# Layer statistics inside the expert layers, and biases by TensorE and unread leading products in a recurrence

### Which function is being tuned?

```python
x = x + _L0_gnn_ref(_layernorm(x), adj, ...)      # graph powers
x = x + _L0_ffn_ref(_layernorm(x), ...)           # 16 experts, top 2, "glu"
x = x + _L1_gnn_ref(_layernorm(x), adj, ...)      # graph convolutions by groups
x = x + _L1_ffn_ref(_layernorm(x), ...)           # 8 experts, top 1, "top1"
x = x + _L2_gnn_ref(_layernorm(x), adj, ...)      # the recurrence
x = x + _L2_ffn_ref(_layernorm(x), ...)           # 8 experts, top 2, "top2"
x = x + _L3_gnn_ref(_layernorm(x), adj, ...)      # attention
x = x + _L3_ffn_ref(_layernorm(x), ...)           # slices and state space

def _layernorm(x, axis=-1, eps=1e-05):
    m = jnp.mean(x, axis=axis, keepdims=True)
    v = jnp.var(x, axis=axis, keepdims=True)
    return (x - m) / jnp.sqrt(v + eps)

def step(h, i):                                   # in _L2_gnn_ref, 256 times
    x = jnp.take(h_e, i, axis=1)
    row = jnp.take(norm_adjT, i, axis=1)
    x_par = jnp.einsum('bj,bjd->bd', row, h)
    iou = x @ W_ioux.T + b_ioux + x_par @ W_iouh.T + b_iouh
    r, z = jnp.split(iou, 2, axis=1)
    r, z = (jax.nn.sigmoid(r), jax.nn.sigmoid(z))
    hc = jnp.tanh(x @ W_coux.T + b_coux + x_par * r @ W_couh.T + b_couh)
    h_new = z * x_par + (1.0 - z) * hc
    h = jax.lax.dynamic_update_slice(h, h_new[:, None, :], (0, i, 0))
    return (h, None)
```

### What was edited?

The three expert layers no longer follow a statistics stage, nor are they followed by one. Inside the layer VectorE takes the moments, variance and reciprocal of part p just before it normalises part p, and ScalarE takes the roots between its copies; the statistics for the next layer come at the end of the layer from moments that are kept while the rows are added. The late adjacency load of "top1" is cut into 16 pieces, two behind each of the first eight row loads of part 2. In the recurrence the bias columns of the three activations are gone: a product of one row (bias as weights, ones as the moving side) adds the bias of a group of four nodes to the PSUM tile. In the fourth step of a group two such products stand in the place of one unread product, and a third is added at its end. 14 unread products stand in front of the first step, ahead of the wait for the weights.

```diff
--- before.py
+++ after.py
@@ -368,6 +368,7 @@
 GROUPS_ROUTED = TILES // ROUTED
 RING = 8
 UC = UP // P
+LATE_PIECES = 16
 
 
 def expert_block(nc, core, name, w_up, w_down, gate_w, gate_b, b_up=None, b_down=None, top=2, capacity=None, guard=False, room=None, late=None):
@@ -395,6 +396,8 @@
         def y(t):
             return y_all[t // each_holds][:, t % each_holds, :]
 
+        half_gap = st.sb("half_gap", [P, TILES])
+        root = st.sb("root", [P, TILES])
         y_t = [st.sb(f"y_t{s}", [P, ROUTED * P]) for s in range(2)]
         upto = st.sb("minus_behind", [P, P])
         number_i = st.sb("expert_number_int", [P, E], mybir.dt.int32)
@@ -444,6 +447,7 @@
         y_ready, y_t_ps, y_t_ready, logits_ps, picked, counted, exp_in, exp_out, slots_ready, table_ready = [st.sem(n) for n in (
             "y_ready", "y_t_transposed", "y_t_ready", "logits_product", "chosen_ready", "counts_ready", "exp_input_ready", "exp_ready",
             "slots_ready", "expert_table_ready")]
+        parts_done, variance, rooted = [st.sem(n) for n in ("parts_done", "variance_ready", "root_ready")]
         sent = [st.sem(f"part_sent{p}") for p in range(len(PARTS))]
         g_loaded = [st.sem(f"rows_loaded{k}") for k in range(2)]
         stored = [st.sem(f"out_stored{k}") for k in range(2)]
@@ -478,11 +482,13 @@
                     for p in range(len(PARTS)):
                         if 2 * m == Q0[p]:
                             sp.wait_ge(sent[p], 16 * top * PARTS[p])
-                            if late and p + 1 == len(PARTS):
-                                late(sp)
                     if m >= 2:
                         sp.wait_ge(g_t_ps, 2 * m - 2)
                     sp.dma_start(g[m % 2][:], core.sorted_in[2 * m * P:(2 * m + 2) * P, :].rearrange("(t p) d -> p t d", p=P)).then_inc(g_loaded[m % 2], 16)
+                    piece = 2 * (m - Q0[-1] // 2)
+                    if late and 0 <= piece < LATE_PIECES:
+                        late(sp, piece)
+                        late(sp, piece + 1)
 
                 def store(m):
                     sp.wait_ge(o_ready, 2 * m + 2)
@@ -649,9 +655,18 @@
                                                         bias=bu[:, bass.ds(expert[n] * UC + c, 1)])
                         last.then_inc(hid_ready, 1)
 
-                for n in range(FIRST_GROUP[2]):
+                def root_of(k, a, b):
+                    act.wait_ge(variance, k + 1)
+                    nc.scalar.activation(root[:, a:b], root[:, a:b], ACT.Sqrt).then_inc(rooted, 1)
+
+                root_of(0, 0, STARTS[1])
+                for n in range(4):
+                    keep_y_t(n)
+                root_of(1, STARTS[1], STARTS[2])
+                for n in range(4, FIRST_GROUP[2]):
                     keep_y_t(n)
                 exp_of(0)
+                root_of(2, STARTS[2], TILES)
                 for n in range(FIRST_GROUP[2], GROUPS_ROUTED):
                     keep_y_t(n)
                 exp_of(1)
@@ -674,6 +689,7 @@
                             copy_w(n + 2)
                     if n + 1 < QT:
                         gate(n + 1)
+                root_of(3, 0, TILES)
 
             @block.vector
             def _(dve):
@@ -682,7 +698,30 @@
                 tokens = lambda a, n: a.unsqueeze(1).to_broadcast([P, n, E])
                 each = lambda a, n: a.unsqueeze(2).to_broadcast([P, n, E])
 
+                def variance_of(a, b):
+                    mean, even, odd = core.mean[:, a:b], core.parts[:, a:b, 0:3], core.parts[:, a:b, 3:6]
+                    mine.step(v.tensor_tensor(mean, even[:, :, 1], odd[:, :, 1], ALU.add))
+                    mine.step(v.tensor_scalar(mean, mean, 0.5, None, ALU.mult))
+                    mine.mark(v.tensor_tensor(root[:, a:b], even[:, :, 2], odd[:, :, 2], ALU.add))
+                    mine.step(v.tensor_tensor(half_gap[:, a:b], mean, odd[:, :, 1], ALU.subtract))
+                    mine.step(v.tensor_tensor(half_gap[:, a:b], half_gap[:, a:b], half_gap[:, a:b], ALU.mult))
+                    mine.step(v.scalar_tensor_tensor(root[:, a:b], root[:, a:b], 1.0 / D, half_gap[:, a:b], ALU.mult, ALU.add))
+                    v.tensor_scalar(root[:, a:b], root[:, a:b], LN_EPS, None, ALU.add).then_inc(variance, 1)
+
+                def inverse_root(k, a, b):
+                    dve.wait_ge(rooted, k + 1)
+                    mine.step(v.reciprocal(core.rstd[:, a:b], root[:, a:b]))
+
+                def moments(p):
+                    a, b = STARTS[p], STARTS[p] + PARTS[p]
+                    for t in range(a, b):
+                        last = v.bn_stats(core.parts[:, t, :], core.x[:, t, :])
+                    last.then_inc(parts_done, 1)
+                    dve.wait_ge(parts_done, p + 1)
+                    variance_of(a, b)
+
                 def normalise(p):
+                    inverse_root(p, STARTS[p], STARTS[p] + PARTS[p])
                     for n in range(FIRST_GROUP[p], FIRST_GROUP[p] + GROUPS_OF[p]):
                         for t in range(n * ROUTED, n * ROUTED + ROUTED):
                             last = v.tensor_scalar(y(t), core.x[:, t, :], core.mean[:, t:t + 1], core.rstd[:, t:t + 1], ALU.subtract, ALU.mult)
@@ -845,11 +884,14 @@
                 mine.join()
                 for n in not_first:
                     mine.mark(v.memset(not_first[n][:, :, 0:1], 0.0))
+                moments(0)
                 normalise(0)
+                moments(1)
                 normalise(1)
                 dve.wait_ge(gate_loaded, 32)
                 choose(0)
                 assign(0)
+                moments(2)
                 normalise(2)
                 choose(1)
                 assign(1)
@@ -890,6 +932,10 @@
                 else:
                     for j in range(ended, TILES + 2):
                         combine(j)
+                v.engine_nop().then_inc(parts_done, 1)
+                dve.wait_ge(parts_done, 4)
+                variance_of(0, TILES)
+                inverse_root(3, 0, TILES)
 
 
 JOINTS = 25
@@ -1179,15 +1225,19 @@
     quarters = [[st.sb(f"adj{j}{i}", [P, B, P]) for i in range(HALVES)] for j in range(HALVES)]
     loaded = st.sem("adj_loaded")
 
-    def load(sp, j):
-        for i in range(HALVES):
-            sp.dma_start(quarters[j][i][:], adj[:, j * P:(j + 1) * P, i * P:(i + 1) * P].rearrange("b p n -> p b n")).then_inc(loaded, 16)
+    EACH = LATE_PIECES // HALVES
+    BATCH = B // EACH
+
+    def load_late(sp, piece):
+        i, b = piece // EACH, piece % EACH * BATCH
+        sp.dma_start(quarters[1][i][:, b:b + BATCH, :], adj[b:b + BATCH, P:2 * P, i * P:(i + 1) * P].rearrange("b p n -> p b n")).then_inc(loaded, 16)
 
     with st.block() as block:
         @block.sync
         def _(sp):
-            load(sp, 0)
-    return quarters, loaded, lambda sp: load(sp, 1)
+            for i in range(HALVES):
+                sp.dma_start(quarters[0][i][:], adj[:, 0:P, i * P:(i + 1) * P].rearrange("b p n -> p b n")).then_inc(loaded, 16)
+    return quarters, loaded, load_late
 
 
 def recurrent_block(nc, core, quarters, loaded, band, push_adj, far_adj, w_ioux_t, w_iouh_t, b_ioux, b_iouh, w_coux_t, w_couh_t, b_coux, b_couh):
@@ -1278,7 +1328,7 @@
                         last = nc.tensor.transpose(ps_t[s][:, k * P:(k + 1) * P], rows[s][:, k, :], core.ident[:])
                     last.then_inc(base_ps, 1)
 
-                pe.wait_ge(loaded, 64)
+                pe.wait_ge(loaded, 16 * (HALVES + LATE_PIECES))
                 for n in range(B):
                     products(n)
                     if n >= 1:
@@ -1324,7 +1374,7 @@
                 mine.step(v.reciprocal(safe[:], safe[:]))
                 v.scalar_tensor_tensor(inv[:], empty[:], 0.0, safe[:], ALU.is_equal, ALU.mult).then_inc(inv_ready, 1)
                 normalise(0)
-                dve.wait_ge(loaded, 64)
+                dve.wait_ge(loaded, 16 * (HALVES + LATE_PIECES))
                 dve.wait_ge(tri_ready, 1)
                 mask(0)
                 for n in range(1, DEEP):
@@ -1343,6 +1393,9 @@
                         v.tensor_tensor(band_sb[:], band_sb[:], inv_of[:], ALU.mult).then_inc(band_ready, 1)
 
 
+WARM_UP = 14
+
+
 def recurrent_scan(nc, core, spare, y_t, base, push_adj, far_adj, w_ioux_t, w_iouh_t, b_ioux, b_iouh, w_coux_t, w_couh_t, b_coux, b_couh):
 
 
@@ -1351,7 +1404,7 @@
     with Stage(nc, "recur_scan") as st:
         wx = st.sb("wx", [P, 3, P])
         wh = st.sb("wh", [P, 3, P])
-        bias = st.sb("bias", [P, 2, 3])
+        bias = st.sb("bias", [1, 2, 3 * P])
         r, xr, cand, kept, minus_slope, offset, minus_fresh, near = [st.sb(n, [P, 2, LANES]) for n in (
             "reset", "reset_sum", "candidate", "kept", "minus_slope", "offset", "minus_fresh", "near")]
         z = [st.sb(f"update{k}", [P, 2, LANES]) for k in range(2)]
@@ -1401,7 +1454,7 @@
         with st.block() as block:
             @block.sync
             def _(sp):
-                col = lambda a, n: a.rearrange("(n p) -> p n", p=P)
```

(38 more changed lines are left out.)

### What does the profiler show before the change?

The page is one execution under the profiler, slowest core; times in us unless marked ns, Lnnn a source line. Parts: engine busy times, 40 slices in busy tenths (PEclk is TensorE's granted clock), DMA queues, the critical chain, the costliest instruction groups (busy, mean ns, idle before and its releaser), DMA issues. The chain is left out here.

```text
span 3671.1 us, 62677 instructions
## 1 busy us (share of the span) xinstructions
PE 2715.6 (74%) x17586; PEld 2286.2 (62%) x17586; DVE 2049.3 (56%) x7215; ACT 1396.5 (38%) x4053; POOL 944.3 (26%) x917
## 2 busy tenths in 40 slices
PE   1853999164697499999998479945522998967877
PEld 1753989154597477777776479934421775436777
DVE  3665455344636767777667624444467774326633
ACT  1521767010296423333222156625631332314433
POOL 0106744300353100000000376353322442012100
PEclk9975999576599789999999589977766997978899
DMA  5121444101334132223320234321100111000034
GB/s 187 57 90 48 139 114 116 55 0 37 94 104 119 32 111 89 103 101 104 110 93 33 76 107 114 96 67 46 40 7 18 63 63 73 0 14 0 0 99 133
DMA packets 243660, 271.09 MB, mean 74 GB/s; under 512 B 41816, under 2 KB 193884, under 8 KB 243420
## 3 DMA queue, kind: packets, MB, share of 16 engines
q1 hardware_dynamic: 221660, 222.01, 19.3%
q0 software_dynamic: 21760, 46.18, 4.2%
HBM read 183.16 MB, written 81.27 MB: 72 GB/s over the span
## 5 line engine op out<-in xcount | busy, mean ns | idle before, releaser
L1469 PE MATMUL _scan_ps_reset_candidate<-x,ident 128*128 128x256 f32 x1024 | 353.9, 429 | 0.0
L648 ACT ACTIVATE top_hidden<-top_ps_up,top_b_up 128x128 f32<-128x128 f32 x960 | 274.9, 369 | 103.4 <-PE top_ps_up L577 97.4
L504 POOL IOTA top_expert_number_int<- 128x8 int32 x2 | 0.3, 138 | 1036.4 <-POOLq L84 1036.4
L577 PE MATMUL top_ps_up<-top_rows_t,top_w_up_here 128*128 128x128 f32 x1920 | 258.3, 278 | 1.4 <-ACT top_rows_t L631 0.6
L585 PE MATMUL top_ps_out<-top_w_down,top_hidden 128*128 x1920 | 254.3, 276 | 0.9 <-DVE top_out L784 0.9
L526 POOL DMA_INDIRECT top_rows_back<-sorted_out,top_slot x192 | 188.9, 984 | 218.4 <-DMA sorted_out<-top_out 138.0
L577 PEld LDWEIGHTS top_ps_up<-top_rows_t,top_w_up_here 128*128 128x128 f32 x1920 | 237.4, 195 | 2.9 <-ACT top_rows_t L631 2.6
L585 PEld LDWEIGHTS top_ps_out<-top_w_down,top_hidden 128*128 128x128 f32 x1920 | 234.4, 193 | 1.4 <-issue 1.4
L784 DVE TENSOR_TENSOR top_out<-top_ps_out,top_b_down 128x128 f32<-128x128 f32 x240 | 69.5, 290 | 241.7 <-PE top_ps_out L585 241.5
L577 PE MATMUL glu_ps_up<-glu_rows_t,glu_w_up_here 128*128 128x128 f32 x1408 | 189.2, 278 | 7.3 <-DVE glu_hidden L774 6.7
L1574 ACT ACTIVATE recur_scan_reset<-_scan_ps_reset_candidate,recur_scan_bias 128x32 f32<-128x32 f32 x256 | 73.6, 288 | 317.9 <-PE _scan_ps_reset_candidate L1469 317.9
(11 more groups left out here) (463 smaller groups left out, 7100.3 us busy)
## 6 DMA issues: line engine op xcount, KB each, us to landing
recur_adj_adj<-adj_band_scaled SPq DMA_DIRECT2D x32, 896.0 KB, 4.6
slice_weights<-make_sw SPq DMA_DIRECT2D x32, 512.0 KB, 2.6
spread_sw<-slice_weights SPq DMA_DIRECT2D x32, 512.0 KB, 3.6
recur_scan_push_adj<-in_push_adj SPq DMA_DIRECT2D x62, 256.0 KB
top_rows<-sorted_in SPq DMA_DIRECT2D x120, 128.0 KB
sorted_out<-top_out SPq DMA_DIRECT2D x120, 128.0 KB
recur_adj_adj<-in_far_adj SPq DMA_DIRECT2D x28, 512.0 KB, 3.9
sorted_in<-table_zeros SPq DMA_DIRECT2D x20, 576.0 KB
```

The costliest lines, as they stand in the source:

```text
L577: last = nc.tensor.matmul(ps_u[n % 2][:, c * P:(c + 1) * P], w_here[n % 2][:, c * P:(c + 1) * P], g_t[n % 2][:], start=True, stop=True)
L648: last = nc.scalar.activation(hid[n % 3][:, c * P:(c + 1) * P], ps_u[n % 2][:, c * P:(c + 1) * P], ACT.Relu, bias=bu[:, bass.ds(expert[n] ...
L1469: return nc.tensor.matmul(out, lhs, rhs, start=start, stop=stop, skip_group_check=True)
```

### How fast was the old version?

| what | value |
|---|---|
| time, median of 3 (lowest, highest) | 3676.68 us (3673.35, 3678.91) |
| profiled execution, its own time | 3672.65 us |
| profiled execution, its span | 3671.1 us |
| granted TensorE clock over the span | 0.848 |
| busy: PE, PEld | 2715.6 us (74%), 2286.2 us (62%) |
| busy: DVE, ACT, POOL | 2049.3 us (56%), 1396.5 us (38%), 944.3 us (26%) |
| the recurrence's steps | from 1287.0 to 1998 us of the span |
| in them PE waited for DVE reset_sum (L1602) | 69.9 us, 190 times |
| in them PE waited for DVE base (L1634) | 18.8 us, 58 times |
| GpSimd scatters of "glu" (L515) | x128, 985 ns each |

### Faster or slower?

The kernel now needs 6.3% more time.

The changed kernel takes 3911.57 us (median of 4 executions, 3876.42 to 3925.34) against 3677.35 us: 1.0631 times as long, 95% interval 1.0596 to 1.0666. Both traces put the loss in one place, the recurrence. Counted from the start of the first step's sigmoid to the start of the last one's it takes 983.4 us instead of 705.7, which is 277.7 more. Everything in front of it is 36.9 us shorter (that first sigmoid starts at 1253.4 instead of 1290.3 us), and everything behind it 11.4 us. The sum, 277.7 - 36.9 - 11.4 = 229.4 us, is the difference of the two spans (3900.5 and 3671.1).

The account below looks back on a forecast made before the run. The prediction took VectorE to bound the path ahead of expert layers and TensorE, at full clock, the recurrence. Savings of 20 (layers) + 1 (stages behind) + 6 (adjacency) + 10 (recurrence) + 1 (leading products) = 38 us gave 3639 us, range 3612 to 3660.

Parts of the forecast that it names:

- the one on the recurrence: Recurrence: TensorE busy 139.7 of 140 us at full clock, so only waits shrink; less a third bias product, net 10 us.
- the way to the other side: Recurrence: less unread work drops TensorE's clock to 0.5 in half of it, steps 3.2 not 2.7 us, 3703 us; slower 0.03.
- Shorter activations: Recurrence: sigmoid from 288 to near 197 ns; reset-sum wait shrinks 17 to 22 us, about 5 us of the tanh count.
- The bias products as such: Recurrence: the third bias product, about 0.22 us in 63 groups, takes back 14 us.
- A warm start of the recurrence: Ahead of the recurrence: 14 products warm the clock early but outlast the weight load; 1 us saved.
- "glu": Expert layer: VectorE's path from first moments to first choice falls from 39.0 to about 31 us, so 8 us off.
- "top1": Expert layer: the tables of parts 1 and 2 end last, so only some 4 us come off.
- The adjacency in 16 pieces: Late adjacency load, 13 us with TensorE idle: in pieces its bytes still compete with the rows; half saved, 6 us.
- "top2" and what follows: Expert layer "top2": 8 us off; stages behind the layers lose a barrier and win a table load, 1 us in all.

### Why was the prediction wrong?

The forecast was 3639 us, 38 us faster; measured were 3911.57 us, 234 us slower. The main cause is that TensorE ran 596 of the recurrence's 983 us at half clock, because one unread product of 128 rows in each group of four steps was given up for products of a single row. With the same products given 128 rows the clock stayed at 1.0 and the kernel took 3611.37 us; with the unread product kept beside the one-row ones it stayed at 1.0 too, and the kernel took 3672.52 us; with the biases on ScalarE and the one unread product dropped it was at 0.5 for 309 us, and the kernel took 3742.27 us (ten executions, 3680.22 to 3778.91) instead of 3622.06. So it takes missing work on 128 rows to lose the clock, and products of one row do not make up for it.

The failed step is the one on the recurrence. It said that only waits shrink and that a third bias product is added, net 10 us won, and took for granted that a TensorE which is busy 139.7 of 140 us at full clock stays at full clock. A busy share of 100% doesn't tell that. The kernel before showed it in its own first steps, where TensorE was fully busy with the same kinds of products, two unread ones in every step among them, and had 0.5 (window of 5 us, busy PE, PEld, DVE, ACT, POOL, then the clock):

```profile
1300.00:1305.00 5.00, 5.00 (x20) 4.25 (x21) 2.59 (x16) 1.44 (x5) 0.00 (x0) 0.50 0.00 0
...
1310.00:1315.00 5.00, 5.00 (x21) 4.25 (x20) 3.04 (x17) 0.86 (x3) 0.00 (x0) 0.50 0.34 132
1315.00:1320.00 5.00, 5.00 (x29) 3.57 (x28) 2.83 (x17) 1.68 (x7) 0.00 (x0) 0.93 0.00 0
```

TensorE had stood idle from 1279 to 1287 us, the clock had fallen at 1281.5, and from the first product at 1287.0 it took until 1315.7 us for it to rise. We read this as a stage that holds the clock with little to spare, in which the products that nobody reads are part of what holds it; dropping one of eight bears it out. In the changed kernel the same half clock at full busy share is found at 1320 us and through most of the next 400:

```profile
1320.00:1330.00 10.00, 10.00 (x37) 8.40 (x38) 5.16 (x29) 1.65 (x9) 0.00 (x0) 0.50 0.32 118
```

The loss of the clock was named as the way to the other side, but at 3703 us and with a chance of 3% for any slower time. Its size was off twice. It was put at half of the recurrence, and it was 596 of 983 us. It was put at 0.5 us a step, and the four steps of a group take 5.2, 3.9, 3.8 and 6.3 us at half clock in the changed kernel (medians), against 3.0, 2.6, 2.4 and 3.0 us at full clock before, so about 2 us a step.

The 277.7 us by which the recurrence grew, term by term:

- Shorter activations: 21.7 us won (700.0 to 678.3 us, biases on ScalarE against biases left out). The forecast was 22 to 27 us of waits, and it named the right term: a sigmoid fell from 288 to 197 ns. The Trainium skill, "ScalarE: Activation LUTs", section "What ACT_TABLE_LOAD costs", puts each column operand at about 93 ns; the 91 ns of this trace agree.
- The bias products as such: 13.5 us lost, as products of 128 rows with the unread product dropped (678.3 to 691.8). The forecast was 14. So at full clock and with 128 rows the two terms net 8.2 us, close to the 10 forecast.
- Their form of one row: in the 30 groups of the changed kernel whose fourth step ran at full clock it took 3.64 us, and in the same groups with 128 rows 3.10. That is 0.54 us, and in 63 groups 34 us. This was not in the forecast, which priced a one-row product like any other, at about 0.22 us. The weight loads into it and out of it start 0.42 and 0.41 us after the one ahead, those of the 128-row form 0.22 us. The Trainium skill, "TensorEngine Tiling (Array Packing)", section "Key Properties", says that a change of the tiling mode drains TensorE; pauses on both sides of the one-row products would fit that, though no run here shows that such a product changes the mode.
- The clock: the rest, 983.4 - 691.8 - 34 = 258 us. A part of it is again the one-row products', which cost more at half clock. In the eight groups that ran at half clock both in the changed kernel and in the one with the biases on ScalarE and the unread product dropped, the fourth step took 5.97 us against 4.15, so 1.8 us more; at full clock (26 groups) it took 3.71 against 3.02, 0.7 us more.
- A warm start of the recurrence: 5.7 us won (705.7 to 700.0), with 14 leading products that run from 1243.5 us; 1 us had been forecast. In the recurrence as it was changed they saved nothing: without them it took 981.2 instead of 983.4 us.

That is -21.7 + 13.5 + 34 + 258 - 5.7 = 278 us.

Outside the recurrence the terms had the right sign and were too small: 48 us came off instead of the 27 forecast.

- "glu": 39 us from the first moments to the first choice were to become 31, and became 25.9. Moments, variance, root and reciprocal of a part of 24 tiles took 6.8 us and not 9 (236.10 to 242.88 us).
- "top1": 4 us were forecast; its first rows were assigned 26.3 us earlier than before, of which 13.6 were there when the graph layer ahead of it ended, so 12.7 were its own; 2.6 of the 26.3 were given back up to the first sorted rows (998.0 to 974.3 us).
- The adjacency in 16 pieces: 6 us were forecast on the thought that its bytes would still hold up the rows. That step was wrong: the wait of 13.4 us shrank to 0.5, and the lead grew from 23.7 to 36.5 us up to the recurrence's first stage.
- "top2" and what follows: 11.4 us, where 8 and a part of 1 had been forecast.

What stays open: the 258 us are the clock's by subtraction. Whether the one-row products' pauses help to lose it, beside the missing product, is argued from 596 us at half clock against 309 without them, not isolated; the products of 128 rows that kept the clock have more rows and no such pauses, both at once. That the pauses alone do not lose it is shown by the kernel with the unread product kept. How much array work holds the clock was not measured.

### What carries over to other kernels?

Where a chain of short dependent steps is held at full clock by products that nobody reads, treat them as part of what keeps the clock: before one is dropped or replaced, look at how the stage got its clock, and keep the array work (rows and columns) of what replaces it. A bias added by TensorE can be spread over all 128 rows (the bias over 128, times ones) and takes less time here than on one row; that turned a loss of 6.3% into a gain of 1.9%. And read the granted clock and the count of products in a window, since a busy share of 100% looks the same at half and at full clock.

### What did the runs show of the hardware beyond that?

TensorE can be busy 100 of 100 us and still be granted 0.52 of its clock, and in the changed kernel this went on from 1265 to 1719 us but for short pieces. Dropping one unread product in eight, 256 columns in four steps, was enough for the clock to fall, and adding one back in each group of the changed kernel made it 239 us faster. A one-row product between 128-row products costs about twice the time from load to load of a 128-row one (0.42 and 0.41 against 0.22 us) at the same number of columns.
